# DLRM tower on one core: Gram products one sample and 32 columns at a time

**Profile.** How to read it: one execution, slowest core, us unless ns; L and a number is a source line. 1 busy time by engine, 2 the same in 40 slices (tenths; PEclk the granted TensorE clock), 3 DMA queues, 4 the chain that set the end, 5 groups by cost and what they waited for, 6 DMA issues and landing times.

```text
span 183.8 us, 2680 instructions
## 1 busy us (share of the span) xinstructions
PE 114.9 (63%) x997; PEld 96.8 (53%) x997; DVE 76.3 (42%) x297; ACT 65.2 (36%) x133; POOL 76.9 (42%) x85
## 2 busy tenths in 40 slices
PE   6499987520086873321175893221179999989794
PEld 5278865210054662211174891111179999988793
DVE  1599913100173940000059740000069849973802
ACT  7276990130223960000064160000063359243810
POOL 4888877777760048778400047777400000000000
PEclk9969997855555999555558699555558999999999
DMA  5998686462120002122100002212100000000000
GB/s 93 336 315 302 222 259 147 135 215 57 43 57 0 2 14 62 47 53 57 43 2 0 0 17 58 56 44 57 43 4 2 0 4 0 4 0 4 0 4 2
DMA packets 6682, 12.67 MB, mean 69 GB/s; under 512 B 2062, under 2 KB 3310, under 8 KB 6669
## 3 DMA queue, kind: packets, MB, share of 16 engines
q1 hardware_dynamic: 4237, 7.51, 13.3%
q0 software_dynamic: 2432, 4.99, 10.0%
HBM read 12.49 MB, written 0.00 MB: 68 GB/s over the span
## 4 chain that ended last, share of the span: by engine, by line
PE 31%; another core or an unknown queue 26%; DVE 15%; issue 14%; ACT 8%; DMA 3%; SPq 0%; DVEq 0%; ACTq 0%
PE ps_h L433 8%; PE ps_gram L403 8%; DVE onehot L511 8%; PE ps_h L460 4%; PE ps_feat L373 4%; DMA ids_all<-in_ids_onehot 3%; PE ps_gram L359 3%; DVE tbl_lo L566 3%; ACT pairs L257 3%; DVE pairs L257 2%; PE ps_h L420 2%; ACT feat_T L237 2%; ACT feat_T L230 1%; DVE products L527 1%
## 5 line engine op out<-in xcount | busy, mean ns | idle before, releaser
L331 POOL DMA_INDIRECT rows<-in_tbl,idx x76 | 76.0, 999 | 53.4 <-DVE direct L527 29.9
L403 PE MATMUL ps_gram<-feat_T 128*59 128x40 f32 x512 | 26.4, 241 | 38.4 <-issue 37.4
L403 PEld LDWEIGHTS ps_gram<-feat_T 128*59 128x59 f32 x512 | 22.3, 151 | 43.0 <-issue 41.7
L257 DVE COPY pairs<-ps_gram 27x80 f32<-27x80 f32 x64 | 18.8, 294 | 60.0 <-ACT pairs L689 27.7
L257 ACT COPY pairs<-ps_gram 27x80 f32<-27x80 f32 x64 | 19.1, 298 | 27.9 <-remote 24.5
L359 PE MATMUL ps_gram<-onehot,tbl_lo 128*128 128x512 f32 x56 | 17.7, 463 | 12.8 <-issue 12.3
L511 DVE TENSOR_SCALAR onehot<-ids_all,row_of 128x1024 fp32r<-128x1024 int32 (+1 forms) x28 | 17.6, 686 | 17.4 <-remote 7.6
L359 PE MATMUL ps_gram<-onehot,tbl_hi 128*128 128x512 f32 x56 | 18.0, 478 | 7.4 <-issue 4.8
L230 ACT COPY feat_T<-ps_feat 128x128 f32<-128x128 f32 (+2 forms) x20 | 12.1, 692 | 27.0 <-PE ps_feat L373 20.6
L359 PEld LDWEIGHTS ps_gram<-onehot,tbl_lo 128*128 128x128 f32 x56 | 12.3, 225 | 17.7 <-issue 14.5
L433 PE MATMUL ps_h<-pairs,w_pair 128*128 128x128 f32 x140 | 18.5, 282 | 3.3 <-DVE pairs L257 2.1
(11 more groups left out here) (46 smaller groups left out, 87.0 us busy)
## 6 DMA issues: line engine op xcount, KB each, us to landing
stage<-in_tbl SPq DMA_DIRECT2D x7, 448.0 KB
ids_all<-in_ids_onehot SPq DMA_DIRECT2D x3, 512.0 KB
rows<-in_tbl,idx POOLq DMA_INDIRECT x76
w_dense<-in_W_top SPq DMA_DIRECT2D x2, 256.0 KB
w_sb<-in_W_top SPq DMA_DIRECT2D x1, 512.0 KB
stage<-in_tbl SPq DMA_DIRECT2D x7, 52.0 KB
dense_sb<-in_r_dense_features SPq DMA_DIRECT2D x1, 256.0 KB
ids_all<-in_ids_onehot SPq DMA_DIRECT2D x1, 256.0 KB
```

Of the source, the lines that this page charges most:

```text
L257: return copy(pairs[Q * r:Q * r + NF, t % 2, :, p0:p0 + GS * (GB - 1) + 1:GS], src)
L331: pool.indirect_dma_start(rows[:, t % 2, rows_slot(n), :], None, tables[n - 1][:, :], bass.IndirectOffsetOnAxis(ap=idx[:, c:c + 1], axis=0 ...
L403: last = nc.tensor.matmul(ps_gram[out0:out0 + half_rows, u % 2, q, :, 0:NSLOT], feats.rearrange("d g n -> d (g n)")[:, 0:half_rows], feats ...
```

**Starting point.**

| | before |
|---|---|
| median of 3 runs | 185.56 us (184.03 to 191.68) |
| the profiled execution | 185.56 us, span 183.8 us |
| TensorE matmul busy | 114.9 us (63%), 997 records |
| TensorE weight load busy | 96.8 us (53%) |
| VectorE busy | 76.3 us (42%), 297 instructions |
| ScalarE busy | 65.2 us (36%), 133 instructions |
| GpSimd busy | 76.9 us (42%) |
| mean granted TensorE clock | 0.776 |

**Task.**

```python
e = jnp.stack([tbl_0[ids[:, 0]], ..., tbl_25[ids[:, 25]]], axis=1)
combined = jnp.concatenate([dense[:, None, :], e], axis=1)      # 512 x 27 x 128
inter = jnp.einsum('bnd,bmd->bnm', combined, combined)
z = jnp.concatenate([dense, inter[:, TRIU_I, TRIU_J]], axis=1)  # TRIU of k=1: 351 pairs
h = jnp.concatenate([z, dense], axis=1)                         # 607
h = jnp.maximum(h @ W_top1 + b_top1, 0.0)                       # 607 x 512
h = jnp.maximum(h @ W_top2 + b_top2, 0.0)                       # 512 x 256
y = h @ W_top3                                                  # 256 x 1
```

**Modification.** A Gram product is now made of one sample alone, as four matmuls: all have the sample's 32 vectors as weights, number r moves the five vectors r + 1, r + 5, ..., r + 17, and its result goes to partitions 32r to 32r + 31. A bank of PSUM so holds `pairs` of 64 samples in the layout that layer 1 reads. VectorE copies the bank of samples 0 to 63 of a tile, ScalarE that of 64 to 127, each with one copy of 128 partitions x 320 elements. The products `direct` are added onto the unused rows in PSUM, by two matmuls against the identity per bank, instead of two transposes and two copies. A signal is given once per tile instead of twice.

```diff
-        pairs = sb("pairs", [P, 2, nc_pair, P])
+        pairs = sb("pairs", [P, 2, NHALF, nc_pair, HB])
...
-        ps_gram = ps("ps_gram", [P, 2, GB, GH, Q])
+        ps_gram = ps("ps_gram", [P, 2, NHALF, 512])
+        ps_pairs = ps_gram[:, :, :, 0:nc_pair * HB].rearrange("p v h (c s) -> p v h c s", c=nc_pair)
...
-        def pick(copy, u, g, r):
-
-            t, a = divmod(u, n_gb)
-            src = ps_gram[Q * g:Q * g + NF, u % 2, :, g % GH, r:NSLOT:4].rearrange("j q c -> j c q")
-            p0 = GS * GB * a + g
-            return copy(pairs[Q * r:Q * r + NF, t % 2, :, p0:p0 + GS * (GB - 1) + 1:GS], src)
+        def copy_pairs(copy, t, half):
+            return copy(pairs[:, t % 2, half, :, :], ps_pairs[:, t % 2, half, :, :])
...
-            def transpose_direct(t):
+            def add_direct(t):
+
                 pe.wait_ge(direct_ready, n_direct * (t + 1))
-                pe.wait_ge(bank_copied[0], direct_use(t))
-                for e in range(2):
-                    last = nc.tensor.transpose(ps_feat[:, 0, e, :], direct[:, e, :], ident[:, :])
-                last.then_inc(bank_full[0], 1)
+                for half in range(NHALF):
+                    for e in range(2):
+                        last = nc.tensor.matmul(ps_pairs[:, t % 2, half, nc_pair - 1 - e, :], direct[:, e, :],
+                                                ident[:, HB * half:HB * (half + 1)], start=False, stop=True,
+                                                skip_group_check=True)
+                last.then_inc(gram_done, 1)
...
-                for a in range(n_gb):
-                    u = t * n_gb + a
...
-                    for q in range(GB):
-                        for half in range(GS // GH):
-                            p0 = GS * (a * GB + q) + GH * half
-                            out0 = Q * GH * half
-                            feats = feat_T[:, t, p0:p0 + GH, :]
-                            last = nc.tensor.matmul(ps_gram[out0:out0 + half_rows, u % 2, q, :, 0:NSLOT],
-                                                    feats.rearrange("d g n -> d (g n)")[:, 0:half_rows],
-                                                    feats[:, :, 1:NSLOT + 1], start=True, stop=True)
-                    last.then_inc(gram_done, 1)
-                    if t == 0 and a == 0:
-                        transpose_direct(t)
...
+                for half in range(NHALF):
+                    for s in range(HB):
+                        feats = feat_T[:, t, HB * half + s, :]
+                        for r in range(NR):
+                            nc.tensor.matmul(ps_pairs[Q * r:Q * (r + 1), t % 2, half, :, s], feats,
+                                             feats[:, 1 + r:1 + NSLOT:NR], start=(s == 0), stop=False,
+                                             skip_group_check=True)
+                add_direct(t)
...
-                    for g in range(GS // 2):
-                        for r in range(4):
-                            last = pick(nc.vector.tensor_copy, u, g, r)
-                    last.then_inc(pairs_dve, 1)
...
+                dve.wait_ge(gram_done, t + 1)
+                copy_pairs(nc.vector.tensor_copy, t, 0).then_inc(pairs_dve, 1)
...
-                        nc.scalar.copy(pairs[:, t % 2, nc_pair - 1, :], ps_feat[:, 0, 0, :])
-                        nc.scalar.copy(pairs[0:Q, t % 2, nc_pair - 2, :], ps_feat[0:Q, 0, 1, :]
-                                       ).then_inc(bank_copied[0], 1)
...
+                act.wait_ge(gram_done, t + 1)
+                copy_pairs(nc.scalar.copy, t, 1).then_inc(pairs_act, 1)
```

More of the change, by code:

```diff
@@ L38 @@
 NSLOT = NF - NDIRECT
-GS = 4
-GH = 2
-GB = 16
+NR = 4
+NHALF = 2
+HB = 64
 HS = 2
@@ L55 @@
 LAST_GROUPS = (4, 5)
-DIRECT_BETWEEN = 6
+DIRECT_BETWEEN = 12
 VEC_PHASE = 1
@@ L76, in dlrm_tower @@
     n_fg = len(FETCH_GROUPS)
-    n_gb = P // GS // GB
-    half_rows = Q * (GH - 1) + NF
     n_direct = len(DIRECT_PAIRS)
@@ L156, in dlrm_tower @@
         ps_feat = ps("ps_feat", [P, 2, 4, P])
-        ps_gram = ps("ps_gram", [P, 2, GB, GH, Q])
-        ps_onehot = ps_gram[:, :, :, :, :].rearrange("p v (h q) g i -> p v h (q g i)", h=HS)
+        ps_gram = ps("ps_gram", [P, 2, NHALF, 512])
+        ps_onehot = ps_gram
+        ps_pairs = ps_gram[:, :, :, 0:nc_pair * HB].rearrange("p v h (c s) -> p v h c s", c=nc_pair)
         ps_h1 = ps("ps_h1", [P, m1, P])
@@ L217, in bank_use @@
         def bank_use(t, k):
-            return (len(range(k % 2, n_fg, 2)) + 1 - k % 2) * t + k // 2
-        def direct_use(t):
-            return (len(range(0, n_fg, 2)) + 1) * (t + 1) - 1
+            return len(range(k % 2, n_fg, 2)) * t + k // 2
         def copy_group(copy, t, k):
@@ L374, in transpose_group @@
                 last.then_inc(bank_full[k % 2], 1)
-            def transpose_direct(t):
+            def add_direct(t):
                 pe.wait_ge(direct_ready, n_direct * (t + 1))
-                pe.wait_ge(bank_copied[0], direct_use(t))
-                for e in range(2):
-                    last = nc.tensor.transpose(ps_feat[:, 0, e, :], direct[:, e, :], ident[:, :])
-                last.then_inc(bank_full[0], 1)
+                for half in range(NHALF):
[4 more added lines that the diff above has]
+                last.then_inc(gram_done, 1)
             def gram(t):
-                if t > 0:
-                    transpose_direct(t)
                 for k in (n_fg - 2, n_fg - 1):
@@ L388, in gram @@
                 if t == 0:
-                    pe.wait_ge(pad_zero, 2)
+                    pe.wait_ge(pad_zero, 1)
                     pe.wait_ge(onehot_copied, n_phase)
-                for a in range(n_gb):
-                    u = t * n_gb + a
[L393 to L397, removed]
-                    for q in range(GB):
-                        for half in range(GS // GH):
-                            p0 = GS * (a * GB + q) + GH * half
-                            out0 = Q * GH * half
-                            feats = feat_T[:, t, p0:p0 + GH, :]
-                            last = nc.tensor.matmul(ps_gram[out0:out0 + half_rows, u % 2, q, :, 0:NSLOT],
-                                                    feats.rearrange("d g n -> d (g n)")[:, 0:half_rows],
-                                                    feats[:, :, 1:NSLOT + 1], start=True, stop=True)
-                    last.then_inc(gram_done, 1)
-                    if t == 0 and a == 0:
-                        transpose_direct(t)
+                if t == (n_phase - 1) % 2:
+                    pe.wait_ge(onehot_copied, n_phase + 1)
+                if t >= 2:
+                    pe.wait_ge(pairs_dve, t - 1)
+                    pe.wait_ge(pairs_act, t - 1)
+                for half in range(NHALF):
[6 more added lines that the diff above has]
+                add_direct(t)
             def layer_1(t):
@@ L416, in layer_1 @@
                     pe.wait_ge(h1_ready, t)
-                if t == nt - 1:
-                    pe.wait_ge(bank_copied[0], direct_use(t) + 1)
                 for m in range(m1):
@@ L428, in layer_1 @@
                     layer_3(t - 1)
-                pe.wait_ge(pairs_dve, n_gb * (t + 1))
-                pe.wait_ge(pairs_act, n_gb * (t + 1))
+                pe.wait_ge(pairs_dve, t + 1)
+                pe.wait_ge(pairs_act, t + 1)
                 for m in range(m1):
@@ L433, in layer_1 @@
                         last = nc.tensor.matmul(h1_at(t, m), w1_pair[:, c, m * P:(m + 1) * P],
-                                                pairs[:, t % 2, c, :], start=False, stop=(c == nc_pair - 1),
+                                                pairs[:, t % 2, :, c, :], start=False, stop=(c == nc_pair - 1),
                                                 skip_group_check=True)
@@ L577, in _ @@
             for t in range(nt):
[L578 to L581, removed]
-                    for g in range(GS // 2):
-                        for r in range(4):
-                            last = pick(nc.vector.tensor_copy, u, g, r)
-                    last.then_inc(pairs_dve, 1)
-                    if t + 1 < nt - 1:
-                        e0 = DIRECT_BETWEEN * (u - t * n_gb)
-                        direct_pairs(t + 1, e0, e0 + DIRECT_BETWEEN)
+                dve.wait_ge(gram_done, t + 1)
+                copy_pairs(nc.vector.tensor_copy, t, 0).then_inc(pairs_dve, 1)
+                if t + 1 < nt - 1:
+                    direct_pairs(t + 1, 0, DIRECT_BETWEEN)
                 if 1 <= t < nt - 1:
@@ L595, in _ @@
                     copy_bank0(t + 1, (2,))
-                    direct_pairs(t + 1, n_gb * DIRECT_BETWEEN, n_direct)
+                    direct_pairs(t + 1, DIRECT_BETWEEN, n_direct)
                     copy_bank0(t + 1, (4,))
@@ L674, in _ @@
                     copy_banks(0, GROUPS_AFTER_PHASE[v - 1])
-                if v == 2:
-                    nc.scalar.copy(pairs[:, :, :, :].rearrange("p u c b -> p (u c b)"),
```

(9 more changed lines are left out.)

**Forecast.** The prediction took TensorE to bound the kernel where the change acts. From 185.6 us it added 86 for more records, subtracted 9.5 for picks and added 3 for direct products: 265 us, range 225 to 320.

**Effect.** Run time went up by 54.7%.

| | before | after |
|---|---|---|
| median of 12 runs | 189.09 us (184.03 to 191.68) | 289.07 us (282.74 to 292.39) |
| ratio | 1 | 1.5467, 95% interval 1.5288 to 1.5646 |
| span of the profiled execution | 183.8 us | 290.1 us |
| instructions in the profile | 2,680 | 9,750 |
| TensorE matmul busy | 114.9 us | 163.4 us |

The ratio compares undisturbed executions with each other, and of the two profiled executions the one of before is among the shorter and the one of after (291.87 us) among the longer, so neither the quotient of the medians nor that of the two spans is quite the ratio.

The account below looks back on a forecast made before the run.

Parts of the forecast that it names:

- 3,584 more records at 24 ns, 86 us, all on TensorE's path.: Gram products, 4,096 records instead of 512: each added one costs 24 ns, estimated between 15 and 28 ns, adding 86 us.
- The old products' 28 ns a record: Tile 2's Gram products before the change: 128 records in 3.59 us, about 67 cycles each with 59 weight and 40 moving columns.
- A floor of about 25 ns between starts: Gram products on TensorE: the skill's stated minimum between instruction starts, by which the added records would cost 90 us.
- The stretches with gathers cost what they did and don't grow with the count.: TensorE while GpSimd gathers rows, six records in 5 us: these stretches last as long as the gathers, so no added cost.
- The picks give 9.5 us back, 4.5 in the last tile and 5 in tile 0.: Copies of `pairs`: whole copies replacing picks save 4.5 us in the last tile, perhaps 5 in tile 0, nothing in tiles 1, 2.
- The direct products add 3 us.: Products `direct` on TensorE: real matmuls instead of transposes add about 3 us.
- The strongest way to the other side: Gram products in four column strips run beside each other, about 3 ns per record, adding 11 us, ending near 181 us.
- The risk of the clock falling to 0.50: Gram products: small products let the clock fall as in gather stretches, half of them doubles, and the time passes 310 us.

**Why the prediction was right in time and wrong in its mechanism.**

The kernel went from 189.09 to 289.07 us, a ratio of 1.55 (1.53 to 1.56), where 265 us and 225 to 320 were forecast. The main cause of the slowdown is that TensorE ran out of instructions. The change turned 512 matmul records of Gram products into 4,096, each with a weight load, and 256 instructions (128 records, 16 KB in the queue of instructions) arrive only every 3.45 to 4.0 us, 27 to 31 ns a record, while the array needs 1.24 to 1.89 us for them: the gaps fall at the block boundaries, with one packet of the queue in each period. Tile 2's products took 27.16 us in eight such blocks, half of it gaps, where they had taken 3.59 us. With one matmul of 20 columns per sample in place of four of 5, the same columns in a quarter of the instructions, the kernel took 193.3 us; with two of 10 it took 228.6 us. With the products slowed to 6.5 us a block, by writing all four of a sample to one strip, the gaps were gone (1,024 records in 51.87 us without a break), so a block comes while the one before is executed and costs time where that is done sooner. The packet itself takes about 1 us of the 3.45; what fills the rest stays open. The Trainium skill, Runtime: NRT & Kernel Launch, section Instruction fetch mechanics, says that instructions are refilled in blocks of 256, 16 KiB, which the trace agrees with (eight packets of 16 KB for 1,024 records); it calls the cost mostly hidden, and here the measurement decides: 1.6 to 2.5 us stand open at each block in tile 3.

- **"3,584 more records at 24 ns, 86 us, all on TensorE's path."** The count and the path were right, and the four stretches of Gram products grew by 95.1 us. The term was too small, 27.16 us / 1,024 = 26.5 ns a record in tile 2, and its reason was wrong. I had the array set the cost, by loaded columns or by a floor per instruction, from the 28 ns of the old products. The array is much faster: 9.7 ns a record at clock 1.00, with 5 or with 20 moving columns, and 14.8 ns at 0.50. That a number between two bounds of the wrong mechanism came near the rate at which instructions arrive was luck.
- **The old products' 28 ns a record.** In the changed kernel's tile 3 the first burst held 158 records before the first gap; a tile of the old kernel had 128 in all, so outside the gathers its products never met the limit, and its trace showed no gap that I could have read the rate from. Its 28 ns belong to 59 weight and 40 moving columns and don't carry over to 32 and 5. They come from tile 2, whose products ran without a gap at clock 1.00 (us, busy and records of each engine, clock):

```profile
149.33:152.92 3.59, 3.59 (x129) 3.54 (x129) 1.62 (x6) 2.80 (x12) 0.00 (x0) 1.00 0.02 5
```

- **A floor of about 25 ns between starts, named beside the term.** The Trainium skill, TensorE: Matmul & The Clock Gate, section Back-to-back issue gap, states it; here 128 records began within 1.24 us, 9.7 ns apart, in four strips at clock 1.00, so the measurement decides against it for this form.
- **"The stretches with gathers cost what they did and don't grow with the count."** Right. The slow stretches of tiles 0 and 1 took 26.9 and 26.3 us, before 26.5 and 25.6, and held 99 and 91 of the 1,024 records; the others came behind them in bursts, so that tiles 0 and 1 grew by 23.7 and 25.0 us, as tiles 2 and 3 without gathers did by 23.6 and 22.8.
- **"The picks give 9.5 us back, 4.5 in the last tile and 5 in tile 0."** Right in tile 0, too much in the last. With the whole copies alone and the old products, tile 0 gave 4.7 us. The last tile gave 1.2: the 4.95 us of picks in the chain were taken as TensorE's wait, but TensorE worked beside them for all but 1.16 us. The medians of that kernel and of the one before were 178.2 and 187.5 us, 9.3 us apart, as the sum had it, but the stages of the traces bear out only some 6 of them. Either way the gain is a tenth or less of what the products cost.
- **"The direct products add 3 us."** Too small: the two matmuls per bank take 1.90 us a tile, 7.6 us in all, where the two transposes of the last tile took 0.22 us.
- **The strongest way to the other side, four strips beside each other at about 3 ns a record.** With all four products of a sample in one strip a record took 53.1 ns at clock 0.50, where it takes 14.8 ns in four. That agrees with strips that run beside each other, though the four then also wrote the same elements of PSUM, and no run separates the two. The forecast overstated the rate (9.7 ns at best), the arrival of instructions hides even that, and its 181 us don't follow: 185.6 + 11 with the other terms as they stood is 190.
- **The risk of the clock falling to 0.50, doubling half of the products.** It fell (0.60 over tile 2's products), but the stretch didn't double, because the starts of bursts stayed 3.45 to 4.0 us apart at either level. The low clock was paid behind them: the 16 records of layer 2 that follow tile 2's products took 3.52 us, and the 16 of the next layer 2, at the high clock again, 2.02 us.

**What to carry to other kernels.**

Count TensorE's instructions, not only its columns. Where a stretch holds more than one block of 256 instructions (here 128 matmul records with their weight loads, 64 float32 matmuls), look for bursts of equal count with "issue" between them at a fixed period; there, work under about 27 ns a record doesn't get faster by getting smaller. A layout that saves copies on other engines is worth having if it doesn't multiply the matmuls: here the copies gave some 6 us by the stages of the trace while the products split into 5 columns each cost 95; one matmul of 20 columns per sample took 96 us off the kernel's time again.

**What the runs showed of the hardware that I hadn't expected.**

- The instructions of TensorE came in blocks of 256, one per 3.45 to 4.0 us where TensorE waited for them, and this was the limit in stretches of small matmuls, with all other DMA queues idle in tile 2 (DMA share 0.02). The 16 KB packet of a block took about 1 us of that.
- Moving 5 or 20 columns made no difference to a record: 9.7 ns either way at clock 1.00, with 32 weight columns in four strips.
- With all four products of a sample in one strip TensorE's records were busy without a break for 40 us (40.00 of 40.00) and the granted clock stayed at 0.50.
- While GpSimd issues gathers, TensorE issues its records far more slowly still: in tile 0 of the changed kernel 99 in the 26.9 us from 71.9 to 98.8, in groups about 0.7 us or more apart, and the kernel before shows the same in its tiles 0 and 1. This wasn't a wait for a block. One packet came in that stretch, at 77.5 us, and the next at 100.9, yet as the stretch ended 231 records ran without a gap, whose instructions must for the most part have been there. The cause of the slow issue wasn't tried and stays open. The record of the burst:

```profile
98.79 3.28 PE L392 MATMUL ps_gram<-feat_T 128*32 128x5 f32 x231 [0.53 <-issue]
```
